# Four edits to a five-stage convolution chain: where two diagonal matrices are made and awaited, a subtraction shared by two engines, smaller clears, and a reordered end of the Fourier stage

## The edit

Four edits, and each is in another stage.

- Last stage: ScalarE makes the two diagonal matrices after the second tanh of the first strip of a body, instead of at the end of the body before. TensorE waits for them ahead of that strip's sum, instead of at the start of the body, ahead of its offset products.
- `l3`: of the 9 row groups of the low part GpSimd subtracts the first 7 and VectorE the last 2, in a new function `low_tail`, which stands after `finish` in VectorE's order.
- Layer 0: instead of whole tiles, only the border columns of the padded tile and one outer row of the activated tile are set to zero before the first strip.
- End of the Fourier stage: VectorE does `size`, one strip of the mix, `ratio` and `angle` for the last group before the mix of the next strip; the angle is stored before that strip's result.

```diff
@@ layer 0, VectorE
             for k in range(2):
-                link(nc.vector.memset(pad[k][:, :, :, :], 0.0))
                 if tiled:
-                    link(nc.vector.memset(act_out[k][:, :, :], 0.0))
+                    link(nc.vector.memset(pad[k][:, :, :, :].rearrange("p a g (c w) -> p (a g c) w", c=TC)
+                                          [:, :, 0:TW + 2:TW + 1], 0.0))
+                    outside = 0 if k == 0 else GS + 1
+                    link(nc.vector.memset(act_out[k][:, outside, :], 0.0))
+                else:
+                    link(nc.vector.memset(pad[k][:, :, :, :], 0.0))
@@ conv16_phase
+    TAIL = 2 if fused else 0
+    BODY = UP_ROWS - TAIL
@@ ScalarE, normalise
                 act.wait_ge(lo_done, n + (N0 + 1))
+                if TAIL:
+                    act.wait_ge(tail_done, n + 1)
@@ GpSimd, low
-                nc.gpsimd.tensor_tensor(inside(up[k][:, 1, :]), exact[k % 2][:, :, :], inside(up[k][:, 0, :]),
-                                        ALU.subtract).then_inc(lo_done, 1)
+                nc.gpsimd.tensor_tensor(inside(up[k][:, 1, :])[:, 0:BODY, :], exact[k % 2][:, 0:BODY, :],
+                                        inside(up[k][:, 0, :])[:, 0:BODY, :], ALU.subtract).then_inc(lo_done, 1)
@@ VectorE
+            def low_tail(b, s):
+
+                n, k = b * STRIPS + s, s % LB
+                dve.wait_ge(up_done, n * 2 + (N0 * 2 + 2))
+                nc.vector.tensor_tensor(inside(up[k][:, 1, :])[:, BODY:UP_ROWS, :], exact[k % 2][:, BODY:UP_ROWS, :],
+                                        inside(up[k][:, 0, :])[:, BODY:UP_ROWS, :], ALU.subtract).then_inc(tail_done, 1)
             def below(b, s):
                 dve.wait_ge(lo_done, n + (N0 + 3))
+                if TAIL:
+                    dve.wait_ge(tail_done, n + 3)
             def body(b, last):
                 ...
                     finish(b, s)
-                (statistics of the sample)
+                    if s == STRIPS - 1:
+                        aggregate(b)
+                    n, s3, later = ahead(b, s, 3)
+                    if TAIL and not (last and later):
+                        low_tail(after if later else b, s3)
@@ sample_phase, ScalarE, strip
                 tanh(n, 1, 1, X1, 2 if last else 1)
+                if k == 0:
+                    act.wait_ge(acc_done, n + 1)
+                    act.sem_inc(act_passed, 1)
+                    diagonals(b)
                 if not last:
                     tanh(n + 1, 0, 1, X0)
                     tanh(n + 1, 1, 0, Y1)
                 ...
                 evict(b, n, k, turns)
-                if not last and k1 == 0:
-                    diagonals(after)
@@ sample_phase, TensorE
-            def gather(n, k):
+            def gather(n, k, bodies):
                 acc = lambda j: ps[:, 1, 1, j, :]
+                if k == 0:
+                    pe.wait_ge(diag_ready, bodies * 2 + 2)
                 pe.wait_ge(dve_done, dve_at(n, END1))
             ...
             with pe.Fori(0, BODIES - 1) as m:
-                pe.wait_ge(diag_ready, m * 2 + 2)
                 for k in range(LB):
-                    strip(m * LB + k, k, False)
-            pe.wait_ge(diag_ready, BODIES * 2)
+                    strip(m * LB + k, k, m, False)
@@ fourier_phase, SyncE
                 for j in range(2):
-                    mix_store(s, j)
                     if s == NG - STRIPS - 1 and j == 0:
                         store_ang(NG - 1)
+                    mix_store(s, j)
@@ fourier_phase, VectorE, after the last group
             sides(NG - 1, 1)
+            size(NG - 1)
             for j in range(2):
                 mix_take(NG - LAG, j)
                 mix_stats(NG - LAG, j)
-            size(NG - 1)
-            mix_take(NG - LAG + 1, 0)
-            mix_stats(NG - LAG + 1, 0)
             ratio(NG - 1, 1)
-            mix_take(NG - LAG + 1, 1)
-            mix_stats(NG - LAG + 1, 1)
             angle(NG - 1)
-            for s in range(NG - LAG + 2, NG):
+            for s in range(NG - LAG + 1, NG):
```

More of the change, by code:

```diff
@@ L100, in build @@
                               [one(f"stored{k}") for k in range(2)],
-                              *(one(name) for name in ("up_done", "lo_done", "whole", "edge_done",
+                              *(one(name) for name in ("up_done", "lo_done", "whole", "tail_done", "edge_done",
                                                        "shifted_hi", "pad_ready", "patched", "fixed", "stat_w", "stat_a",
@@ L796, in conv16_phase @@
         chain, to_group, from_group, to_act, from_act, mean_ready, rows_out = keep["group_sems"]
-        (loaded, old_loaded, tile_done, taken, stored, up_done, lo_done, whole, edge_done, shifted_hi, pad_ready,
+        (loaded, old_loaded, tile_done, taken, stored, up_done, lo_done, whole, tail_done, edge_done, shifted_hi, pad_ready,
          patched, fixed, stat_w, stat_a, stat_c) = keep["strip_sems"]
@@ L1018, in _ @@
                 dve.sem_inc(pad_ready, 1)
+                dve.sem_inc(tail_done, 2)
             link(nc.vector.memset(raw[0][3 * C:P, 0, :], 0.0))
@@ L1116, in finish, with aggregate @@
                 ins.then_inc(stat_w, 1)
+            def aggregate(b):
+                dve.wait_ge(stat_w, b * STRIPS + (N0 + STRIPS))
+                dve.sem_inc(passed, 1)
+                nc.vector.bn_aggr(sample_mv[:, :], sample_stats[:, :, :, :].rearrange("p s n v -> p (s n v)")) \
+                    .then_inc(stat_a, 1)
+                dve.wait_ge(stat_a, b + (Z + 2))
+                nc.vector.tensor_scalar(keep["stats"][:, bass.ds(b, 1), :].rearrange("p n v -> p (n v)"),
+                                        sample_mv[:, :], 1.0, None, ALU.mult).then_inc(stat_c, 1)
             def body(b, last):
@@ L1124, in body @@
                     finish(b, s)
[L1125 to L1131, removed]
+                    if s == STRIPS - 1:
[3 more added lines that the diff above has]
+                        low_tail(after if later else b, s3)
                 dve.wait_ge(stat_c, b + (Z + 1))
             for s in range(2):
+                if TAIL:
+                    low_tail(0, s)
                 below(0, s)
+            if TAIL:
+                low_tail(0, 2)
             strips(dve, body)
@@ L1303, in _ @@
             act.wait_ge(w_in, 32)
-            act.sem_inc(act_passed, 1)
-            diagonals(0)
             tanh(0, 1, 0, Y1)
@@ L1343, in gather, with strip @@
                 ins.then_inc(acc_done, 1)
-            def strip(n, k, last):
+            def strip(n, k, bodies, last):
                 k1 = (k + 1) % LB
@@ L1358, in strip @@
                     offsets(k1, 1, 0)
-                gather(n, k)
+                gather(n, k, bodies)
             pe.wait_ge(gelu_done, 1)
@@ L1365, in _ @@
             with pe.Fori(0, BODIES - 1) as m:
-                pe.wait_ge(diag_ready, m * 2 + 2)
                 for k in range(LB):
-                    strip(m * LB + k, k, False)
-            pe.wait_ge(diag_ready, BODIES * 2)
+                    strip(m * LB + k, k, m, False)
             for k in range(LB):
-                strip(N - LB + k, k, k + 1 == LB)
+                strip(N - LB + k, k, BODIES - 1, k + 1 == LB)
         @block.vector
```

## The computation

```python
# layer 0: tile-wise norm over 4x4 tiles, PReLU, 3x3 conv inside each 64x64 tile (zero padding)
# layer 1: 3x3 conv over the image
# layer 2: fractional Fourier transform in both directions, abs and angle/pi, 1x1 mix by w
x = x + _L2_conv_ref(_gn(x), alpha, w)
# layer 3: 1x1 conv, depthwise 3x3, batch norm, exact gelu, 1x1 to two offsets,
#          tanh, bilinear sampling of the normalised x at grid + offset
out = einsum('oi,bihw->bohw', proj_w, x) + proj_b
h = depthwise3x3(out) + dw_b
h = gelu((h - mean) * rsqrt(var + eps) * bn_g + bn_b)
offset = tanh(einsum('oc,bchw->bohw', off_w, h)) * (1/(H-1), 1/(W-1))
x = x + bilinear_sample(x, grid + offset)
```

## Where the time went without the edit

| | before |
|---|---|
| time, median of 3 | 10413.11 us (10410.79 to 10427.35) |
| the profiled execution's own time | 10419.24 us |
| its span in the profile | 10417.5 us |
| TensorE (PE) busy | 9499.0 us, 91% |
| VectorE (DVE) busy | 8649.9 us, 83% |
| ScalarE (ACT) busy | 7338.6 us, 70% |
| GpSimd (POOL) busy | 4780.8 us, 46% |
| mean granted TensorE clock | 0.967 |

### One profiled run, no edit

How to read it: one execution, slowest core, us unless ns; L and a number is a source line. 1 busy time by engine, 2 the same in 40 slices (tenths; PEclk the granted TensorE clock), 3 DMA queues, 4 the chain that set the end, 5 groups by cost and what they waited for, 6 DMA issues and landing times. The chain is left out here.

```text
span 10417.5 us, 144897 instructions
## 1 busy us (share of the span) xinstructions
PE 9499.0 (91%) x48709; PEld 4162.8 (40%) x48710; DVE 8649.9 (83%) x8796; ACT 7338.6 (70%) x5585; POOL 4780.8 (46%) x1495
## 2 busy tenths in 40 slices
PE   0399997999989999999999999999679998999999
PEld 0133332555534444444444444444234443444443
DVE  8777777899957888888888888888677777999998
ACT  0377775999957777777777777777467776666666
POOL 3277776555522222222222222222045556999998
PEclk6699998999999999999999999999889999999999
DMA  9666665999934666666666666666688888999998
GB/s 368 244 230 226 230 231 183 278 296 297 293 95 146 205 216 201 214 207 208 214 203 216 202 212 210 207 216 202 226 239 255 255 255 268 326 330 327 327 330 283
DMA packets 780801, 2518.35 MB, mean 242 GB/s; under 512 B 68176, under 2 KB 464976, under 8 KB 596304
## 3 DMA queue, kind: packets, MB, share of 16 engines
q1 hardware_dynamic: 780752, 2517.75, 74.4%
HBM read 1575.86 MB, written 941.62 MB: 242 GB/s over the span
## 5 line engine op out<-in xcount | busy, mean ns | idle before, releaser
L1638 PE MATMUL ft_psb<-col_m,ft_zh 128*128 128x512 f16 x8192 | 2436.1, 379 | 0.0
L981 PE MATMUL l_ps<-l_up,l_w_hi 128*64 128x512 f16 x6144 | 1879.9, 381 | 167.1 <-DVE l_down L1084 93.6
L981 PE MATMUL l_ps<-l_down,l_w_hi 128*64 128x512 f16 x6144 | 1882.8, 382 | 0.0
L1696 POOL CAST ft_xh<-ft_raw 128x2048 f16<-128x2048 f32 x128 | 241.9, 1889 | 3470.7 <-DVE ft_raw L1793 3470.7
L943 POOL TENSOR_TENSOR l_up<-l_exact,l_up 128x2304 f16<-128x2304 f32 x256 | 1137.2, 4442 | 1074.1 <-DVE l_down L1084 790.7
L1638 PE MATMUL ft_psb<-col_m,ft_zl 128*128 128x512 f16 x4096 | 1552.4, 379 | 0.0
L635 PE MATMUL l_ps<-l_pad,l_wt 128*64 128x512 f32 x6144 | 1320.7, 593 | 37.7 <-POOL l_pad L536 37.7
L1627 PE MATMUL ft_psa<-row_m,ft_xh 128*128 128x512 f16 x4096 | 1222.8, 380 | 49.9 <-DVE ft_zl L1787 32.6
L1787 DVE SCALAR_TENSOR_TENSOR ft_zl<-ft_psa,ft_zh 128x1024 f16<-128x1024 f32 x512 | 624.3, 1219 | 688.2 <-ACT ft_zh L1708 688.2
L1638 PEld LDWEIGHTS ft_psb<-col_m,ft_zh 128*128 128x128 f16 x8192 | 801.4, 98 | 966.9 <-ACT ft_y L1715 0.8
L981 PE MATMUL l_ps<-l_down,l_w_lo 128*64 128x512 f16 x3072 | 1168.5, 380 | 0.0
(11 more groups left out here) (294 smaller groups left out, 19958.1 us busy)
## 6 DMA issues: line engine op xcount, KB each, us to landing
x_dram<-l_res SPq DMA_DIRECT2D x256, 1024.0 KB, 4.8
ft_pair<-both_dram SPq DMA_DIRECT2D x256, 1024.0 KB, 7.9
l_raw<-x_dram SPq DMA_DIRECT2D x224, 864.0 KB, 8.1
l_raw<-in_xr SPq DMA_DIRECT2D x128, 1280.0 KB, 7.2
xs_raw<-in_xr SPq DMA_DIRECT2D x128, 1024.0 KB, 4.8
ft_raw<-x_dram SPq DMA_DIRECT2D x512, 256.0 KB, 8.1
both_dram<-ft_mg SPq DMA_DIRECT2D x512, 256.0 KB, 7.0
both_dram<-ft_an SPq DMA_DIRECT2D x512, 256.0 KB, 3.4
```

The costliest lines, as they stand in the source:

```text
L981: ins = nc.tensor.matmul(ps[half * HALF:(half + 1) * HALF, h, j, :], wts[:, half, kx, :], two[:, :, kx:kx + W], start=(kx == 0 and wts is ...
L1638: ins = nc.tensor.matmul(ps_b[:, i % 2, pc, :], z[i][:, wc, im * W + pc * P:im * W + (pc + 1) * P], col_m[:, half, wc, 1 - im:3 - im, :].r ...
```

## On the chip

The edit saved 1.2% of the run time.

| | before | after |
|---|---|---|
| time, median | 10412.07 us (10410.79 to 10427.35, 4 runs) | 10295.38 us (10286.95 to 10298.13, 4 runs) |
| the profiled execution's own time | 10419.24 us | 10294.3 us |
| its span | 10417.5 us | 10292.5 us |
| PE busy | 9499.0 us, 91% | 9495.6 us, 92% |
| DVE busy | 8649.9 us, 83% | 8813.8 us, 86% |

The ratio after to before is put at 0.9878, with a 95% interval of 0.9865 to 0.989. The medians of the table give 0.9888, which lies inside it: 117 us, and 125 us between the two profiled executions, of which the one of before lay 7 us above its median. TensorE's work is the same. VectorE has 164 us more, although 12 us of clears are gone.

What follows compares the result with a forecast made beforehand. It took a GpSimd-VectorE loop to bound l3, then TensorE, and TensorE, nearly always busy, to wait for the diagonals in the last stage. 80 + 47 + 10 + 10 = 147 us gave 10266 us, range 10225 to 10315.

Steps and rivals of the forecast that it cites:

- 80 us for the subtraction shared in the convolution of layer 3: Convolution l3: sharing the subtraction shortens the GpSimd-VectorE loop until TensorE binds; 0.63 us a strip, 80 us.
- 47 us for the diagonal matrices: Last stage: TensorE's 2.08 us wait for the diagonal matrix shrinks; 1.5 us at each of 31 boundaries, 47 us.
- 10 us for the smaller clears: Layer 0: clears run from 396.70 to 410.38 us with nothing else going on; small ones leave 3 us, 10 us saved.
- 10 us for the end of the Fourier stage: End of the Fourier stage: ratio no longer behind a mix awaited for 12.68 us; last angle about 10 us earlier.
- a loop sets the pace: Convolution l3: GpSimd subtracts 4.40 us, then waits 4.43 us for VectorE's copies, 8.83 us a strip; TensorE doesn't set the pace.
- VectorE's two rows would take 0.6 us within VectorE's idle time: Convolution l3: VectorE's two rows, 512 elements, take 0.6 us and fit into its 1.98 us of idle time.
- TensorE's busy time, 8.01 us a strip: Convolution l3: with the loop at about 7.9 us TensorE binds, 1025.39 us over 128 strips, against 8.92 us a strip.
- 0.28 us of waits: Convolution l3: some waits stay above TensorE's 8.01 us, so the gain is taken as 0.63 us a strip.
- the loop as 8.83 us: Convolution l3: GpSimd's 4.40 us subtraction plus its 4.43 us wait for VectorE's copies; becomes about 7.9 us.
- 1.5 us for each of 31 boundaries: Last stage: gain between bodies of four strips, as VectorE at 47.85 us and GpSimd at 47.88 us leave little more.
- The memory queues: Last stage and l3: queues at 0.95 and 0.85 keep both loops at memory's pace; 10440 us, chance of slower 0.02.

## Afterwards

### Why the prediction was right on the whole, and wrong about the convolution of layer 3

The forecast was 10266 us in a range of 10225 to 10315 us, from four terms: 80 us for the subtraction shared in the convolution of layer 3, 47 us for the diagonal matrices, 10 us for the smaller clears, and 10 us for the end of the Fourier stage. Measured were 10295.38 us against 10412.07 us. By stages the two profiled executions differ by 46, 51, 12 and 14 us in these four, and by 2 us in a stage that nothing touched. The direction was right and the range held. The three smaller terms were 2 to 4 us too small, and the largest was 34 us too large, so the sum promised 147 us and 117 us came by the medians.

**The main cause of the outcome** is two loops made shorter, and each was shown by taking its part back alone. In the convolution of layer 3 the loop of GpSimd's subtraction and VectorE's copies got 0.39 us shorter a strip (8.45 to 8.06 us in the plain strips). With GpSimd subtracting all nine row groups again the kernel took 10344.45 us, and the convolution's stage 1173.3 instead of 1130.4 us. In the last stage TensorE no longer waits 2.08 us for the diagonal matrices once in a loop body of four strips. With the matrices made and awaited at the old place the kernel took 10345.99 us, and the last stage 1654.1 instead of 1604.2 us.

**The convolution of layer 3: the mechanism was right, the cost of VectorE's share was not.** The forecast read that a loop sets the pace, in which GpSimd subtracts and VectorE then copies, and that TensorE waits. It held: GpSimd's record fell from 4.40 to 3.47 us (3.43 us were forecast). The step that failed is that VectorE's two rows would take 0.6 us within VectorE's idle time. They take 0.70 us where GpSimd is idle, but the record is 1.65 us, since the instruction stands until GpSimd's subtraction is over and ends 0.55 us behind it. So the rows do not run beside GpSimd's but after them, on the loop. That is shown in two ways. With 16 elements instead of 512 in VectorE's share the record still took 1.13 us and ended 0.05 us after GpSimd's; alone it took 0.18 us. With VectorE's two rows subtracted earlier, directly behind its copies, they took 0.70 us, but the instruction behind them, an addition to the 16 border elements of the result that had taken 0.18 us, then took 3.44 us and ended with GpSimd's subtraction; the kernel took 10592.48 us. The Trainium skill, "SBUF — State Buffer", section "SBUF: two separate sides", states that a VectorE instruction with two SBUF inputs and a GpSimd instruction that reads SBUF share a pair of ports by an exclusive lock: who starts first holds it for the whole instruction and the other is blocked. The records of 1.65, 1.13 and 3.44 us on VectorE agree, and so does GpSimd's, which grew from 3.47 to 3.78 us when VectorE started first.

What it cost that the 512 elements follow GpSimd's subtraction is about the difference to the kernel with 16 elements: 10237.57 us, with a stage of 1074.5 instead of 1130.4 us. Had the two rows fitted in as forecast, the stage would have given about 1176.3 - 1074.5 = 102 us rather than 46 us. That is an estimate from the two traces, and rather an upper bound, as that kernel also does less work on VectorE. The forecast took only 80 us, so a second error hid part of the first:

- It took TensorE's busy time, 8.01 us a strip, as the least that a strip can take, and let 0.28 us of waits stand above it. With 16 elements on VectorE TensorE's busy time for the same products was 1005 us over the stage instead of 1025 us, 7.85 us a strip, and the strips of the same stretch took 8.13 us instead of the 8.29 us forecast. So TensorE's busy time in this stage with waits was no floor; why it fell isn't shown. The waits were forecast well.
- It read the loop as 8.83 us, from a strip in which VectorE also clears an edge row. Four of the eight strips of an image took about 8.45 us, and the mean was 8.69 us. This didn't enter the 80 us, since 7.9 us and a shorter loop both lie below 8.01 us. The kernel after has 8.06 us in the plain strips and 8.32 us in the mean: 0.37 us a strip, 47 us over 128.

**The last stage: right, and for a second reason too.** Forecast were 1.5 us for each of 31 boundaries between bodies. A body of four strips went from 50.99 to 49.56 us, which is 1.43 us, or 44 us in all. The other 7 us are four bodies that used to last 1.7 us more: behind the wait of 2.08 us TensorE's granted clock was 0.53 for 3.6 us, and sixteen matrix products took 8.82 us instead of 7.13 us. No body did so in the four kernels without the wait, and four did again with the wait put back. The forecast had no term for this: 1.5 us a body came out near 1.43 us, and that the stage's 51 us lay within 4 us of the term is in part luck, since the fall cost little. The memory queues, named as the strongest way to the other side, did not bind in the kernel before: they went from 330 to 339 GB/s in a body, at a busy share of 0.98, and from 255 to 266 GB/s in the convolution, with 277 GB/s in the kernel with 16 elements. (The 10440 us given for that way don't follow from its own terms: 0.3 us over 128 strips are 38 us more, less the 20 us of the two small savings, so about 10431 us.)

**The clears: right.** They went from 13.7 us to 1.2 us, and ScalarE's first work on a strip began 11.3 us earlier; 12 us came off where 10 us were forecast, since 3 us had been left for the small ones. The load of the strip now comes last. No run took this edit back alone; the 12 us rest on these rows and on the stage.

**The end of the Fourier stage: right in kind, 4 us short.** The forecast counted the waiting for the mix alone. VectorE used to wait 12.68 us for the products of a mix, and the last group's ratio also stood behind the evaluation and statistics of that mix (1.28 and 1.29 us). Against that, VectorE now waits 2.18 us for the magnitudes ahead of `size`, and the ratio starts 13 us earlier. The angle also stood behind another mix, which is 1 us more. So the last angle ended 14 us earlier against the start of the stage: at 7431.36 instead of 7459.31 us, with 13.9 us of that due to the stages ahead. No run took this edit back alone; that it gives 14 us rests on the stage, which took 4690.1 us before and 4675.5 to 4676.8 us in all five kernels that have the edit.

### What to carry to other kernels

Before work is moved from GpSimd to an idle VectorE, look at whether the moved instruction reads two SBUF tensors and would run beside one of GpSimd's that reads SBUF: then the two follow one another, and only the faster rate of VectorE is gained (here 0.93 us off GpSimd for 0.55 us on VectorE), not the overlap. A copy with one input was held by a GpSimd clear in this kernel too (see below). Look also at what stands behind it in VectorE's order, since that may be the next to be blocked. The sign in a trace is a short instruction with a long record that ends together with the other engine's. Read the length of a loop over a whole round of its strips, not from the one next to the row that is quoted. An engine at 96% that waits once a body can gain more than the shorter body, if its clock falls behind the wait.

### What the runs showed of the hardware that was not expected

- A VectorE addition of 16 elements took 3.44 us where it started while a GpSimd subtraction of 1792 elements ran, and 0.18 us otherwise; the time blocked stands in its record as busy time, not as idle time before it. VectorE's statistics (`BATCH_NORM_STATS2`, 2.47 us for four) took the same time beside GpSimd's subtraction and without it.
- Blocking goes both ways: with VectorE 0.24 us ahead, GpSimd's record grew from 3.47 to 3.78 us.
- A VectorE copy of 16 elements with one input took 3.96 us at the start of each fp16 convolution, in the kernel before and after. It began 0.04 us after a GpSimd clear and ended with it (7561.85 and 7561.82 us); VectorE's copy of 16 elements out of PSUM that follows (`mean`) took 0.17 us. So an instruction with two inputs is not the only one that is held. In the kernel after:

```profile
7557.89 3.96 DVE L1003 COPY l_m<-stats 128x16 f32<-128x16 f32 x1 [0.53 <-PEq L1491]
...
7557.85 3.97 POOL L944 MEMSET l_up<- 128x4644 f16 x1 [211.36 <-POOLq L1491]
```

- Behind a TensorE idle time of 2.08 us the granted clock fell to 0.53 over 3.6 us in 4 of 31 bodies, seven or eight bodies apart, and each fall cost 1.7 us.
